# A fused perceiver-block kernel: scale and offset of the up-projection's norm moved into ScalarE's copy, the preparation regrouped, first loads on a second queue

### Which function is being tuned?

```python
# block 1
Q, K, V = x_text @ Wq, x_vision @ Wk, x_vision @ Wv
scores = einsum(Q, K) / sqrt(DH)
topv, topi = top_k(scores, 32)
probs = softmax(topv)
c_t = einsum(mean over heads of scattered probs, V)
x = layernorm(x_text, g_norm_in, b_norm_in)
scale_in, shift_in = split(c_t @ W_film_in + b_film_in)
x = x * (1.0 + mod_gate * scale_in) + mod_gate * shift_in
y = irfft(rfft(x, n=2 * L) * rfft(K_s4d, n=2 * L))[:, :L] + x * D_skip
scale_out, shift_out = split(c_t @ W_film_out + b_film_out)
y = y * (1.0 + mod_gate * scale_out) + mod_gate * shift_out
xt = x_text + y
h = layernorm(xt, g_ffn, b_ffn)
xt = xt + gelu(h @ W1 + b1) @ W2 + b2
# K_s4d[d, l] = 2 Re sum_n C (exp(dt A) - 1) / A * exp(dt A l), from 64 complex states
# block 3
c_norm = centroids / norm(centroids)
logits = x_norm @ c_norm.T + x @ w_route.T
```

### What does the change do?

The scale and offset of the up-projection's norm go into ScalarE's copy of the transposed rows (two instructions of 128 columns, with a scale and an offset for each partition), and W1 and b1 are used as loaded. The FiLM bias becomes a matmul row; ScalarE copies all FiLM products out, and GpSimd, in place of VectorE, multiplies the norm's weights in. VectorE takes the fourth of the four lag products from GpSimd. The centroids and the last matmul of the convolution's kernel move into the first steps of the loop. In each step, `hn` moves ahead of one removal of the largest on VectorE, its transposes ahead of the self-attention's output product, and the first half of the up-projection ahead of the next tile's key product. ScalarE's queue issues the first loads (head, tokens, context of tile 0) and the FiLM weights; the context's semaphore is split in two.

```diff
             load(a3[:, :, :], d["a3"], "ld_a")
             load(vm8[:, :], d["vmask"], "ld_vm")
-            load(head[:, :], d["head"], "ld_head")
-            sp.dma_start(xT[0][:, :, :], d["xT"][0]).then_inc(ld_xT[0], 16)
             tokens(0)
-            contexts(Tile(0))
...
             load(cols[:, :], d["cols"], "ld_k")
             load(one0[:, :], d["one0"], "ld_k")
-            load(wvT, d["WvT"], "ld_film")
-            sp.wait_ge(s["scratch_out"], 32)
+            sp.wait_ge(s["scratch_out"], 16)
+            masks(Tile(0))
+            load(awqk, d["awqk"], "ld_rows")
+            sp.wait_ge(s["any_v"], 1)
+            load(any_dram, anyv[:, 2:3], "scratch_any")
+            load(rows5[:, :, :], d["rows5"].broadcast_to([128, 5, D]), "ld_rows")
+            sp.dma_start(xT[1][:, :, :], d["xT"][1]).then_inc(ld_xT[1], 16)
             rest(Tile(0))
...
-            sp.wait_ge(s["prod_g"], 1)
-            sp.wait_ge(s["setup_prod"], 3)
+            sp.wait_ge(s["setup_prod"], 4)
...
+            pool.wait_ge(s["ld_vm"], 16)
+            link(nc.gpsimd.tensor_copy(valid, vm8[:, :]))
+            ts(vm[:, :], valid, MASKED, -MASKED, ALU.mult, ALU.add).then_inc(s["setup_v"], 1)
...
-            pool.wait_ge(s["film_g"], 1)
-            pool.wait_ge(s["uu_v"], 1)
-            tt(ang[:, 24:32, :], expw[:, 0:8, :], uu[:, 3, :].rearrange("p (o b) -> p o b", o=1).broadcast_to([128, 8, D]), ALU.mult).then_inc(s["prod_g"], 1)
-
-            pool.wait_ge(s["cent_ss"], 1)
-            link(ts(cent_s[:, :], cent_s[:, :], TINY, None, ALU.max))
-            root_wide(cent_s[:, :], cent_r[:, :], nw_h[0:NE, 0:1], nw_t[0:NE, 0:1], NE).then_inc(s["cent_rs"], 1)
-
             norm_inputs(Tile(0))
...
+            def film_inputs():
+
+                pool.wait_ge(s["film_a"], 1)
+                pool.wait_ge(s["ld_rows"], LD_ROWS)
+                pool.wait_ge(s["setup_prod"], 4)
+                for f, n in ((film1, 128), (film2, 65)):
+                    link(tt(film_t[0:n, :], f[0:n, 0:D], bin_[0:n, :], ALU.mult))
+                    link(tt(f[0:n, D:2 * D], f[0:n, D:2 * D], film_t[0:n, :], ALU.add))
+                    ins = tt(f[0:n, 0:D], f[0:n, 0:D], gin[0:n, :], ALU.mult)
+                    if n == 128:
+                        link(ins)
+                ins.then_inc(s["film_g"], 1)
...
+            film_inputs()
...
-                    nc.gpsimd.tensor_tensor(xt_b[:, :], xt[:, :], b2[:, :], ALU.add).then_inc(s["xtb_g"], 1)
                 if c:
                     norm(3, c)
                     length(c)
                 if a:
                     weights(a, 0)
+                if a and a.n == 1:
+                    centroids()
+                if b:
+                    nc.gpsimd.tensor_tensor(xt_b[:, :], xt[:, :], b2[:, :], ALU.add).then_inc(s["xtb_g"], 1)
                 if dd:
...
+                if a and a.n == 1:
+                    act.wait_ge(s["kf_mm"], 1)
+                    copy(kern_f[:, :], D1[0:NF, 0:D], "kf_sb")
...
                 if following:
                     query(following)
+                if b:
+                    A(ahead[:, :], b1[:, 0:1], ACT.Gelu)
                 if c:
                     wait(act, s["r_mm"], one(c))
                     A(r_c[:, :, :, :].rearrange("p j b t -> p b j t"), C0[:, D:2 * D].rearrange("p (b j t) -> p b j t", b=BT, j=2), ACT.Copy).then_inc(s["r_a"], 1)
                 if b:
-                    A(ahead[:, :], b1[:, 0:1], ACT.Gelu)
                     wait(act, s["hT_mm"], one(b))
-                    copy(hT[:, :], B0[:, 0:D], "hT_a")
+                    for k in range(2):
+                        ins = A(hT[:, 128 * k:128 * k + 128], B0[:, 128 * k:128 * k + 128], ACT.Identity, bias=bffn[:, k:k + 1], scale=gffn[:, k:k + 1])
+                    ins.then_inc(s["hT_a"], 1)
+                if b:
+                    gelus(act1, 0, B1, b1, "w1a_mm", "ga_a", b)
                 if following:
                     keyed(following)
                 if b:
-                    gelus(act1, 0, B1, b1, "w1a_mm", "ga_a", b)
                     gelus(act1, 1, B0, b1, "w1b_mm", "gb_a", b)
...
+            act.dma_start(head[:, :], d["head"]).then_inc(s["ld_head"], 16)
+            act.dma_start(xT[0][:, :, :], d["xT"][0]).then_inc(ld_xT[0], 16)
+            act.dma_start(ctx_t1[0][:, :, :], d["ctxT1"][0]).then_inc(ld_ctx[0], 16)
+            act.dma_start(ctx_t2[0][0:64, :, :], d["ctxT2"][0]).then_inc(ld_ctx[0], 16)
             act.wait_ge(s["ld_a"], 16)
             A(a3[:, 2, :], a3[:, 2, :], ACT.Exp).then_inc(s["setup_dt"], 1)
             act.wait_ge(s["setup_ang"], 1)
             A(ang[:, 18, 0:128], s4a[:, 0, :], ACT.Exp).then_inc(s["setup_exp"], 1)
+            act.dma_start(wvT, d["WvT"]).then_inc(s["ld_film"], 16)
+            act.dma_start(wff[:, :, 0:2 * D], d["W_film_in"]).then_inc(s["ld_film"], 16)
+            act.dma_start(wff[:, :, 2 * D:4 * D], d["W_film_out"]).then_inc(s["ld_film"], 16)
+            act.dma_start(brow, d["b_film"]).then_inc(s["ld_film"], 16)
...
             act.wait_ge(s["film_mm"], 1)
+            A(film1[:, 0:2 * D], B0[:, :], ACT.Copy, scale=mgate)
             A(film1[:, 2 * D:4 * D], B1[:, :], ACT.Copy, scale=mgate)
-            A(film2[0:64, 2 * D:4 * D], D1[0:64, :], ACT.Copy, scale=mgate[0:64, :]).then_inc(s["film_a"], 1)
+            for k, bank in enumerate((D0, D1)):
+                A(film2[:, 2 * D * k:2 * D * k + D], bank[0:65, 0:D], ACT.Identity, bias=row64[0:65, :], scale=mgate[0:65, :])
+                ins = A(film2[:, 2 * D * k + D:2 * D * k + 2 * D], bank[0:65, D:2 * D], ACT.Copy, scale=mgate[0:65, :])
+            ins.then_inc(s["film_a"], 1)
             act.wait_ge(s["qkw_mm"], 1)
             A(qk_w[:, :, :].rearrange("p a b -> p (a b)"), C0[:, :], ACT.Copy, scale=0.25).then_inc(s["qkw_sb"], 1)
             query(Tile(1))
-            act.wait_ge(s["cent_t"], 1)
-            A(route[:, :, NE:2 * NE], S[1][:, 0:2 * NE].rearrange("p (a b) -> p a b", a=2), ACT.Copy).then_inc(s["route_a"], 1)
-            act.wait_ge(s["b1_mm"], 1)
-            for k in range(2):
-                ins = A(w1[:, k, :], w1[:, k, :], ACT.Copy, scale=gffn[:, k:k + 1])
-            ins.then_inc(s["w1_a"], 1)
+            keyed(Tile(1))
             act.wait_ge(s["kt_mm"], 1)
-            copy(kern_t[:, :, :], PC[:, :, 0:D], "kt_sb")
-            act.wait_ge(s["kf_mm"], 1)
-            copy(kern_f[:, :], D1[0:NF, 0:D], "kf_sb")
-            keyed(Tile(1))
+            copy(kern_t[:, :, :], BB[:, :, 0:D], "kt_sb")
...
+                    V.scalar_tensor_tensor(cent2, cent[:, :], 1.0, cent[:, :], ALU.mult, ALU.mult, accum_out=cent_s[:, :]).then_inc(s["cent_ss"], 1)
                     tokens(8, 12)
...
-                if a:
-                    take8(a, 0, 3)
                 if b:
                     wait(dve, s["rs0_g"], one(b))
                     V.tensor_scalar(hn[:, :], xt[:, :], mv[0][:, 0:1], rstd[0][:, 0:1], ALU.subtract, ALU.mult).then_inc(s["hn_v"], 1)
+                if a:
+                    take8(a, 0, 3)
...
-            dve.wait_ge(s["ld_vm"], 16)
-            link(V.tensor_copy(valid, vm8[:, :]))
-            V.tensor_scalar(vm[:, :], valid, MASKED, -MASKED, ALU.mult, ALU.add)
-            link(V.reduce_max(anyv[:, 0:1], valid, AXX))
-            link(V.reciprocal(anyv[:, 1:2], anyv[:, 0:1]))
-            V.tensor_tensor(anyv[:, 2:3], anyv[:, 0:1], anyv[:, 1:2], ALU.mult).then_inc(s["setup_v"], 1)
...
-            root_rows(0, 0, N_FIRST)
-            dve.wait_ge(s["srs_v"], 1)
-            maxima(first, 0)
-            take(first, 0)
-
...
+            dve.wait_ge(s["setup_v"], 1)
+            link(V.reduce_max(anyv[:, 0:1], valid, AXX))
+            link(V.reciprocal(anyv[:, 1:2], anyv[:, 0:1]))
+            V.tensor_tensor(anyv[:, 2:3], anyv[:, 0:1], anyv[:, 1:2], ALU.mult).then_inc(s["any_v"], 1)
+
+            root_rows(0, 0, N_FIRST)
+            dve.wait_ge(s["srs_v"], 1)
+            maxima(first, 0)
+            take(first, 0)
...
-            dve.sem_inc(s["uu_v"], 1)
-            products(1)
-            products(2)
-
-            dve.wait_ge(s["ld_cent"], LD_CENT)
-            link(V.tensor_tensor(cent2[:, :], cent[:, :], cent[:, :], ALU.mult))
-            V.reduce_sum(cent_s[:, :], cent2[:, :], AXX).then_inc(s["cent_ss"], 1)
-            dve.wait_ge(s["ld_any"], 16)
-            link(V.tensor_copy(text_m[:, :], tm8[:, :]))
-            V.scalar_tensor_tensor(text_m[:, :], text_m[:, :], 1.0 / H, anyb[:, :], ALU.mult, ALU.mult).then_inc(s["tm_ready"], 1)
+            for k in range(1, 4):
+                products(k)
 
             take8(first, 0, 2)
             find8(first, 0, 3)
             take8(first, 0, 3)
             probs(first, 0)
-
-            dve.wait_ge(s["film_mm"], 1)
-            dve.wait_ge(s["ld_film"], LD_FILM)
-            dve.wait_ge(s["ld_k"], LD_K)
-            for rows, f_in, dst in ((slice(0, 128), B0, film1), (slice(0, 64), D0, film2)):
```

(148 more changed lines are left out.)

51 lines of the change are left out of this document (23 added, 28 removed).

### What did one profiled run look like?

How to read it: one execution, slowest core, us unless ns; L and a number is a source line. 1 busy time by engine, 2 the same in 40 slices (tenths; PEclk the granted TensorE clock), 3 DMA queues, 4 the chain that set the end, 5 groups by cost and what they waited for, 6 DMA issues and landing times.

```text
span 633.4 us, 12729 instructions
## 1 busy us (share of the span) xinstructions
PE 567.7 (90%) x4394; PEld 426.0 (67%) x4394; DVE 508.4 (80%) x1773; ACT 291.6 (46%) x750; POOL 280.6 (44%) x651
## 2 busy tenths in 40 slices
PE   2776697789999999999999999999999999998866
PEld 1535446376878687777777777868686868675755
DVE  6796367878989898989898989888898989976433
ACT  3110313346464646465546464545555554545522
POOL 4864202672535444444535353535353535252521
PEclk9996557999999999999999999999999999999988
DMA  7873030303030303040303030312111120000000
GB/s 180 323 258 142 0 114 2 115 2 107 18 108 8 118 2 124 2 124 2 124 1 119 6 97 29 84 42 71 54 56 70 34 91 10 1 10 2 9 1 17
DMA packets 16836, 42.38 MB, mean 67 GB/s; under 512 B 2722, under 2 KB 9458, under 8 KB 16260
## 3 DMA queue, kind: packets, MB, share of 16 engines
q1 hardware_dynamic: 16772, 41.57, 20.4%
HBM read 39.40 MB, written 2.16 MB: 66 GB/s over the span
## 4 chain that ended last, share of the span: by engine, by line
PE 67%; DVE 9%; issue 4%; ACT 2%; POOL 2%; POOLq 0%; DVEq 0%
PE BB L1104 9%; PE D L1104 9%; PE BB L1127 8%; PE SS L1092 4%; PE SS L1093 4%; PE D L1121 4%; DVE ang L809 3%; PE PC L1227 2%; PE PC L1229 2%; PE PC L1262 2%; PE BB L1187 2%; PE BB L1188 2%; PE BB L1221 2%; PE BB L1222 2%; PE SS L1079 2%
## 5 line engine op out<-in xcount | busy, mean ns | idle before, releaser
L521 POOL TENSOR_SCALAR var_in<-mv 128x1 f32<-128x1 f32 x64 | 13.9, 218 | 254.6 <-DVE mv L741 145.2
L776 DVE MATCH_REPLACE8 work<-top,work 128x257 f32<-128x257 f32 x192 | 77.3, 410 | 0.0
L1104 PE MATMUL D<-ang,e_w 128*128 128x128 f32 x512 | 72.3, 288 | 0.0
L1104 PEld LDWEIGHTS D<-ang,e_w 128*128 128x128 f32 x512 | 64.3, 198 | 10.1 <-issue 10.1
L770 DVE MAX8 top<-work 128x8 f32<-128x257 f32 x192 | 71.0, 411 | 0.0
L1121 PE MATMUL D<-expw,ang 128*128 128x256 f32 x256 | 64.7, 383 | 1.2 <-ACT ang L594 0.9
L1104 PE MATMUL BB<-ang,w 128*128 128x128 f32 x512 | 63.0, 283 | 0.9 <-ACT ang L589 0.9
L1104 PEld LDWEIGHTS BB<-ang,w 128*128 128x128 f32 x512 | 60.0, 196 | 4.0 <-issue 2.6
L1127 PE MATMUL BB<-expw,ang 128*128 128x256 f32 x256 | 57.9, 379 | 0.0
L615 ACT ACTIVATE expo<-SS,nmax,srs 128x257 f32<-128x257 f32 x64 | 32.7, 562 | 53.9 <-DVE work L756 53.7
L1121 PEld LDWEIGHTS D<-expw,ang 128*128 128x128 f32 x256 | 46.8, 190 | 9.5 <-DVE ang L809 1.9
(11 more groups left out here) (261 smaller groups left out, 1273.0 us busy)
## 6 DMA issues: line engine op xcount, KB each, us to landing
ctx_n<-in_ctx_n SPq DMA_DIRECT2D x16, 768.0 KB
ctx_t<-in_ctxT SPq DMA_DIRECT2D x16, 514.0 KB
ctx_t<-in_ctxT SPq DMA_DIRECT2D x16, 257.0 KB
xT<-in_xT SPq DMA_DIRECT2D x16, 128.0 KB, 2.3
x_all<-in_x SPq DMA_DIRECT2D x4, 512.0 KB, 12.7
out<-out_sb SPq DMA_DIRECT2D x16, 128.0 KB, 1.7
ctx_l<-in_ctx_l SPq DMA_DIRECT2D x16, 96.0 KB
w<-in_W SPq DMA_DIRECT2D x1, 1024.0 KB
```

The source lines that it names most:

```text
L776: V.match_replace(work[:, 2 * q + k, :], top[:, 2 * q + k, 8 * r8:8 * r8 + 8], work[:, 2 * q + k, :], TAKEN).then_inc(chains["taken"], 1)
L1104: ins = MM(bank[:, 128 * m:128 * m + 128], w[:, k, at:at + 128], xs[:, 128 * k:128 * k + 128], start=k == 0, stop=k == 1)
```

### How fast was the old version?

| what | before |
|---|---|
| median of three runs | 629.05 us (628.9 to 631.32) |
| the profiled execution's own time | 635.15 us |
| its span | 633.4 us |
| TensorE busy | 567.7 us, 90% |
| VectorE busy | 508.4 us, 80% |
| ScalarE busy | 291.6 us, 46% |
| GpSimd busy | 280.6 us, 44% |

### What did the forecast say?

The prediction took the preparation, a chain across engines, as what the change acts on, with VectorE's work then setting the loop's start and TensorE nearly full in the steady loop. Sum: 629 - 22 + 2 - 3 = 606 us, range 596 to 615.

### Did it help?

The kernel now needs 3.6% less time.

| what | before | after |
|---|---|---|
| median of four runs | 629.26 us (628.9 to 631.32) | 606.74 us (606.59 to 608.02) |
| ratio, 95% interval | | 0.964 (0.9615 to 0.9665) |
| the profiled execution's own time, its span | 635.15, 633.4 us | 606.63, 604.8 us |
| TensorE busy | 567.7 us, 90% | 554.8 us, 92% |
| VectorE busy | 508.4 us, 80% | 499.2 us, 83% |

The gain is 22.5 us. The two spans differ by 28.6 us, since the profiled execution of before lay 5.9 us above this median; the first experiment tells what most of that may be.

The account below looks back on a forecast made before the run.

Parts of the forecast that it names:

- inserted work and loads: Start of the loop: inserted centroid work and ScalarE issuing loads before its first exponentials may lose some microseconds; +2 in the sum.
- the steady loop: TensorE's wait before the key product, 3.8 us in 13 pieces, should vanish behind the up-projection, worth about 3 us.
- VectorE's work sets the loop's start: Preparation: VectorE's work ends near 48 us instead of 57.85, so the loop's first product of probabilities starts near 52 us.
- the term of 22 us: Preparation: the product needing tile 0's probabilities starts near 52 us instead of 74.10 us, 22 us earlier.
- Half clock in the first steps: First steps of the loop: low clock should remain, over a similar stretch; no gain in the sum.
- the first term: The 22 us by which the loop's product of tile 0's probabilities was to start earlier.
- the rival that the prediction named: Each step: ScalarE's split copy and later key copies make TensorE wait, 1.8 us in 15 steps, about 636 us; slower 0.04.
- VectorE's lag products: Preparation: the last two took 8.83 us beside GpSimd's; three alone should take 6.9, 2 less.
- Loads from ScalarE's queue: Start: earlier scores and loads spare VectorE some 3 us of waits; ScalarE issuing loads before its first exponentials may lose some microseconds.

Follow-up runs that it names:

- the first experiment: The kernel before, unchanged, profiled once more: one execution of 633.82 us, with a steady step of again 32.55 us.

### Why was the prediction right, and where its reasons were not?

**The main cause.** The kernel took 22.5 us less mainly because a serial chain between TensorE's sums over the convolution's lags and the loop is gone: the one-column matmuls for the bias b1, the scaling of W1, the copy of the lag sums, the convolution's last product, its copy, and the next tile's key product, each on TensorE or ScalarE and each waiting, by a semaphore or by its place in the engine's order, for the one before. TensorE came to it by these rows of the trace of before:

```profile
46.76 3.21 PE L1328 MATMUL PC<-ang,cols 64*32 64x256 f32 x64 [2.96 <-DVE ang L1005]
55.02 0.38 PE L1335 MATMUL SS<-head,cent 8*128 8x8 f32 x2 [5.04 <-DVE cent L1048]
```

The chain is the stretch from 55 us to the loop's first scores at 70.37 us; in the new trace the sums over the lags end at 54.2 us and the scores begin at 54.18. With the whole chain put back alone, the changed kernel took 619.94 us instead of 606.74, 13.2 us more: its loop's first product came 10.8 us later, and the rest was lost behind it, where TensorE's granted clock was 0.50 from 60 to 84 us. That run also won 2.6 us back: it copies the transposed rows with one plain instruction in place of the two with scale and offset, which saves 0.22 us in each of 12 steady steps. The chain is thus worth about 13.2 + 2.6 = 15.8 us, the clock behind it included. With the old order at the end of each step put back alone, the kernel took 609.86 us, 3.1 us more. The two make about 18.9 of the 22.5 us, if they add up, which no run tried. Beside these two runs the kernel before took 628.23 and 627.85 us, against 629.26 beside the change, so these two differences may be 1.0 and 1.4 us too small. The last 1 to 4 us were not isolated. One part of them stands in the rows above: ahead of the chain TensorE had waited 5.04 us for the centroids, which VectorE normalised behind its FiLM products. The change took that wait away too, and put other work ahead (the lag sums end at 54.2 us now, and ended at 49.97 before); no run put it back.

**The forecast of 606 us against 606.74.** The sum was right to 0.7 us by luck: one of its terms was too large, and a gain that it did not hold made up for most of that. In the traces the start came 17.1 us earlier instead of 22, the first step gained 3.5 us that were not in the sum, the second step lost 0.3 us where 2 us had been set aside for inserted work and loads, and the steady loop gave what was forecast. The first point below rests on a row of before (VectorE's last for tile 0's probabilities) and one of the changed kernel (the weights of the loop's first product of probabilities, on GpSimd), the fourth on the last two, of before:

```profile
64.68 0.17 DVE L788 RECIPROCAL rsum_row<-psum_row 128x2 f32<-128x2 f32 x1
```

```profile
53.92 1.42 POOL L561 TENSOR_SCALAR wsel<-head,rsum_row,tm_tile 128x32 f32<-128x32 f32 x4
```

```profile
37.93 6.63 POOL L497 TENSOR_TENSOR ang<-expw,uu 128x2048 f32<-128x2048 f32 x1 [2.62 <-DVEq L1021]
40.09 6.62 DVE L1005 TENSOR_TENSOR ang<-expw,uu 128x2048 f32<-128x2048 f32 x1
```

- *"VectorE's work sets the loop's start" is the step that failed.* The prediction counted VectorE's instructions down to 48 us, had tile 0's probabilities ready some 2.4 us later, and let the loop's first product of probabilities follow at 52 us. VectorE did finish them at 51 us, near the count. But the product came at 56.99 us: ahead of it TensorE had its own work, FiLM products from 30.24 to 43.2 us, then the sums over the lags and the first scores. The old trace hinted at it: there the probabilities were ready at 64.85 us, and the product came 9.25 us later. GpSimd would not have allowed 52 us either: behind the FiLM multiplications that the change gave it and a normalisation, it made the weights of that product (`wsel`) only from 53.92 to 55.34 us. With 4.7 us more work on VectorE, its probabilities came 5.2 us later, and TensorE waited for them for 0.81 us only. So the last 4.4 us of VectorE's relief bought nothing there, and the term of 22 us was 17.1 in the traces. Not all of the relief was idle, though: without the 4.50 us that it waited for b1, the old VectorE would have had the probabilities at about 60.4 us (an estimate: 64.85 - 4.50), later than 56.99, and the centroids' 5.04 us were a wait for VectorE.
- *Half clock in the first steps was forecast to stay over a similar stretch, and mostly went.* TensorE's granted clock was 0.50 (1.2 GHz) from 54 to 92 us before and 1.00 (2.4 GHz) from 54 to 69 us after, where the first step's matmuls now stand; this step went from 37.05 to 33.51 us in the traces, 3.5 us that the sum did not hold. It filled most of the hole of the first term. Two runs bear on what the clock costs. Eleven useless matmuls in the idle places of the old preparation made the old kernel 3.65 us faster (624.2 beside 627.85); the loop's first product came 2.9 us earlier, with the clock at 1.00 from 42 to 56 us. And with only the last convolution product and the key product put back ahead of the loop, the loop's first product came 2.4 us later, but the kernel took 616.65 us, 9.9 us more: TensorE waited 0.76, 0.47 and 1.30 us between them, its clock then fell to 0.50, and the first two steps took 37.1 and 36.6 us instead of 33.5 and 31.6. That such waits are what makes the clock fall is argued and not shown: in a run with more work on VectorE it fell to 0.50 as well, with one wait of 0.81 us ahead of it. The Trainium skill says of this, on the page "TensorE: Matmul & The Clock Gate", section "What's actually happening", that "the default state is throttled, and activity releases the throttle". The rows at 0.50 behind the waits agree with it; the old trace from 80 to 92 us does not, where TensorE was busy for 11.85 of 12 us and the clock stayed at 0.50.
- *The steady loop, 3 us forecast, 3.1 us measured* with the old order put back (609.86 us), 2.5 of it in 12 steady steps of 0.21 us. The size is right for a reason half seen. TensorE's wait ahead of the key product, 0.29 us a step, is gone as forecast. But the rival that the prediction named, ScalarE's split copy, is real too: it holds up the weight loads of the up-projection and costs 0.22 us a step (31.96 us with it, 31.74 with one plain copy), not the 1.8 us that would have turned the result.
- *VectorE's lag products* (multiplications of 128x2048). Three alone were estimated at 6.9 us from one of 2.29; they took 6.74. Two beside GpSimd's had taken 8.83: the first 2.29 us, the second 6.62 us, and it ended 2.15 us after GpSimd's had. The Trainium skill's page "SBUF — State Buffer", section "SBUF: two separate sides", calls the port pair of these two engines "an exclusive lock, not a bandwidth split". The 6.62 us of the second, about as long as the rest of GpSimd's and a whole one of its own, agree with that. The estimate was right; how much of the 2 us reached the start no run shows.
- *Loads from ScalarE's queue.* The prediction left some microseconds for them either way. With all of them back on SyncE's queue the kernel took 608.63 us, in four runs from 607.28 to 612.98; that does not separate 1.9 us from none.

**What stays open.** How the last 1 to 4 us divide between the centroids' wait, VectorE's relief and the earlier first scores, and what picks the moment at which the clock falls: of four runs of one kernel, that with longer work on VectorE, one took 606.75 and another 612.42 us, at mean granted clocks of 0.98 and 0.955.

### What carries over to other kernels?

Look in a preparation for the serial chain that runs into the loop's start, link by link through two engines, and move each link to where it is first needed or into a copy that is made anyway. Counting down one engine's instructions is not enough: count those of the engine that asks for its result too. Price a short wait of TensorE at its clock as well: 2.4 us of added delay came with 9.9 us of time here. And when a pass over the weights is folded into a copy in the loop, price the copy in every step: here it took back 2.6 us of what the fold freed.

### What did the runs show of the hardware that was not expected?

- TensorE can stay at 0.50 while it works without a gap: in the trace of before it was busy for 11.85 of the 12 us from 80 to 92 us and the granted clock stayed at 0.50 throughout.
- The same loop of instructions ran in either of two steady cycles, 32.55 us or 32.17 us a step; the longer has an added wait of 0.25 us of TensorE for one VectorE result in nearly every step. In one trace of the kernel before, a single step of 32.16 us stood among those of 32.55.
- Work that does nothing, placed in TensorE's waits, made a kernel faster by 3.65 us (ratio 0.994, 0.9921 to 0.9959).
- A VectorE multiplication of 128x2048 that started beside one of GpSimd's took 6.62 us, and 2.29 us alone.
